# Two experts in the two banks of a score buffer in the second layer, and the last norm's root begun from the logarithm

### What does this kernel compute?

```python
def _moe(x, rw, rb, w1, b1, w2, b2):            # second layer, D = 128, FF = 512, E = 8
    xf = x.reshape(T, D)
    router_weights = jax.nn.softmax(xf @ rw + rb, axis=-1)
    topw, topi = jax.lax.top_k(router_weights, K)
    topw = jax.nn.softmax(topw, axis=-1)
    combine = jnp.zeros((T, E), xf.dtype).at[jnp.arange(T)[:, None], topi].add(topw)
    h = jax.nn.gelu(jnp.einsum('td,edf->etf', xf, w1) + b1[:, None, :], approximate=False)
    eo = jnp.einsum('etf,efd->etd', h, w2) + b2[:, None, :]
    out = jnp.einsum('etd,te->td', eo, combine)
...
x = _layernorm(x + _moe(x, router_w, router_b, e_w1, e_b1, e_w2, e_b2), ln3_g, ln3_b)   # (x - m) / sqrt(v + 1e-5) * g + b
```

### Which lines change?

The first products of the second layer's experts go by turns, two experts each, to the first and the second bank of the score buffers. An `fc1` of expert 2 and later waits for the Gelu of four wide steps before it rather than of two. In ORDER the gates' transpose and bias product stand at other places, with one `fc2` and one `fc1` exchanged. The root of the last norm is computed as that of the four norms in BY_LOG: ScalarE takes a logarithm and an exponential, VectorE follows with one Newton step in place of an integer first guess and three steps. ScalarE's set of tables is changed back for it.

```diff
--- before.py
+++ after.py
@@ -43,7 +43,7 @@
 ROW_BV, ROW_BO, ROW_LN = 0, 4, 8
 NROW = 14
 ROOT_GUESS, NEWTON = 0x5F3759DF, 3
-BY_LOG = [("sa",), ("ctx",), ("ln1",), ("ln2",)]
+BY_LOG = [("sa",), ("ctx",), ("ln1",), ("ln2",), ("ln3",)]
 EXP_TABLES, GELU_TABLES = "natural_log_exp_and_others", "gelu_and_others"
 PRING = 6
 RAW = 2
@@ -143,7 +143,7 @@
     fill 4; max 3 0 1 *2; mcols 3 0 1; av 3 0 0; oev 3 0 0; fill 2; mt 3 0 1; fill 3; unit 3 0 1 *2; fill 5;
     av 3 0 1; oev 3 0 1; otr 3 0 0; otr 3 0 1; fill 4; aturn 3 0; fill 3; oproj 3 0; norma ln2; normb ln2; normc ln2;
     resid 4 0; fill 20; turn ln2; fill 4; route 1 0; rsoft 1 0; fc1 1 0 *2; rgate 1 0; fc1 1 0 *2; fc2 1 0 *2;
-    fc1 1 0 *2; fc2 1 0; fc1 1 0; gturn 1 0; fc2 1 0 *2; gbias 1 0; fc1 1 0; fc2 1 0 *3; norma ln3; normb ln3; final
+    fc1 1 0 *2; fc2 1 0 *2; gturn 1 0; fc1 1 0; fc2 1 0; fc1 1 0; gbias 1 0; fc2 1 0 *3; norma ln3; normb ln3; final
 """
 
 
@@ -357,9 +357,13 @@
             nq = 128 * q_tiles(a)
             return [(g * nq, nq, COL_BQ + a * NG + 2 * gp + g, (COL_BQ_LO - COL_BQ, COL_LO_Q)) for g in range(2)]
 
-        def hidden(t, L, c):
-
-            return t[:, c // 2, (c % 2) * 256:(c % 2 + 1) * 256] if L == 0 else t[:, 0, c * 128:(c + 1) * 128]
+        def hidden(t, L, c, part=0):
+
+            return t[:, c // 2, (c % 2) * 256:(c % 2 + 1) * 256] if L == 0 else t[:, part, c * 128:(c + 1) * 128]
+
+        def part_of(t, L):
+
+            return t // 2 % 2 if L == 1 else 0
 
         block = ctx.enter_context(nc.Block())
 
@@ -577,7 +581,7 @@
                     if t >= PRING:
                         wait_p_used(act, t)
                     for c in range(NC):
-                        dst, src = hidden(P[t % PRING], L, c), hidden(ps_sc[t % 2], L, c)
+                        dst, src = hidden(P[t % PRING], L, c), hidden(ps_sc[t % 2], L, c, part_of(t, L))
                         ins = act.activation(dst, src, ACT.Gelu, bias=col(COL_B1 + (L * E + e) * NC + c))
                     ins.then_inc(wide_done, 1)
                 elif s[0] == "oev":
@@ -864,14 +868,9 @@
                         pe.wait_ge(expert_loaded[e], 32)
                         if e == 0:
                             wait_done(pe, ("turn", "ln2"))
-                    if t >= 2:
-                        pe.wait_ge(wide_done, t - 1)
-                    else:
-
-                        for o in EARLY[2 * t:2 * t + 2]:
-                            wait_done(pe, o)
+                    pe.wait_ge(wide_done, t - 1 if L == 0 or e < 2 else t - 3)
                     for c in range(NC):
-                        dst, m = hidden(ps_sc[t % 2], L, c), slice(c * 128, (c + 1) * 128)
+                        dst, m = hidden(ps_sc[t % 2], L, c, part_of(t, L)), slice(c * 128, (c + 1) * 128)
                         if L == 0:
 
                             n = slice(h * HT * 128, (h + 1) * HT * 128)
```

### What did one profiled run look like?

One profiled execution on the slowest core, in us unless ns is written; L12 is line 12 of the kernel. 1 busy time (PEld: TensorE's weight loads), 2 busy tenths in 40 slices (PEclk: granted clock), 3 DMA queues, 4 the chain that ended last, 5 costly groups with the idle time before them and its releaser, 6 DMA issues. The chain is left out here.

```text
span 254.0 us, 4905 instructions; the slowest of 8 cores (248.9 to 254.0 us)
## 1 busy us (share of the span) xinstructions
PE 226.1 (89%) x1784; PEld 186.2 (73%) x1784; DVE 158.5 (62%) x509; ACT 124.2 (49%) x247; POOL 44.9 (18%) x67
## 2 busy tenths in 40 slices
PE   5897899999999978879999999999888988787991
PEld 5873477667757645567999999999677668666991
DVE  5389999999887574856262536365696333535225
ACT  3391057657678563157682247371703752325750
POOL 3792520000435040015003000000000034001000
PEclk9998589999999995776999999999977999999998
DMA  6964750000020053000030022645300000000000
GB/s 139 270 171 99 218 182 0 3 1 3 3 83 1 3 182 87 0 3 0 4 103 4 10 72 95 169 112 135 73 3 0 0 3 0 3 0 5 0 0 10
DMA packets 7391, 14.28 MB, mean 56 GB/s; under 512 B 883, under 2 KB 1736, under 8 KB 7368
## 3 DMA queue, kind: packets, MB, share of 16 engines
q1 hardware_dynamic: 7368, 13.97, 20.0%
HBM read 12.86 MB, written 0.07 MB: 51 GB/s over the span
## 5 line engine op out<-in xcount | busy, mean ns | idle before, releaser
L571 ACT ACTIVATE P<-ps_sc 128x1024 f32<-128x1024 f32 (+2 forms) x46 | 43.5, 985 | 44.4 <-PE ps_sc L775 32.2
L1030 DVE TENSOR_REDUCE m_raw<-ps_ring 128x1 f32<-128x512 f32 (+1 forms) x96 | 53.0, 595 | 7.3 <-PE ps_ring L713 4.0
L581 ACT ACTIVATE P<-ps_sc,cols 128x256 f32<-128x256 f32 (+1 forms) x96 | 33.8, 444 | 23.2 <-PE ps_sc L880 18.5
L893 PE MATMUL ps_ring<-w,P 128*128 128x128 f32 x320 | 38.3, 275 | 0.0
L893 PEld LDWEIGHTS ps_ring<-w,P 128*128 128x128 f32 x320 | 36.9, 192 | 0.3
L703 PE MATMUL ps_ring<-k_m,q 128*128 128x512 f32 x64 | 27.1, 499 | 1.8 <-DMA k_m<-k_st 0.5
L1174 DVE SCALAR_TENSOR_TENSOR x<-ps_ring,comb,x 128x128 f32<-128x128 f32 x39 | 12.2, 347 | 23.8 <-PE ps_ring L893 23.8
L528 ACT ACTIVATE hi_part<-ps_ring,cols 128x256 fp32r<-128x256 f32 (+2 forms) x40 | 17.5, 524 | 10.4 <-PE ps_ring L663 9.3
L775 PE MATMUL ps_sc<-q,k_m 128*128 128x256 f32 x128 | 21.2, 294 | 0.5 <-DVE q L1065 0.5
L775 PEld LDWEIGHTS ps_sc<-q,k_m 128*128 128x128 f32 x128 | 19.2, 197 | 3.2 <-DVE q L1065 1.1
L805 PE MATMUL ps_of<-P,v_aug 128*32 128x256 f32 (+1 forms) x384 | 21.2, 348 | 0.0
(11 more groups left out here) (163 smaller groups left out, 387.2 us busy)
## 6 DMA issues: line engine op xcount, KB each, us to landing
w<-in_w SPq DMA_DIRECT2D x24, 256.0 KB, 3.6
watt<-in_watt SPq DMA_DIRECT2D x4, 512.0 KB, 5.0
w_raw<-in_w SPq DMA_DIRECT2D x8, 256.0 KB, 3.5
k_m<-k_st SPq DMA_DIRECT2D x8, 128.0 KB, 2.4
rows<-in_rows SPq DMA_DIRECT2D x1, 896.0 KB, 9.6
watt<-in_watt SPq DMA_DIRECT2D x4, 128.0 KB, 5.2
w_raw<-in_mask SPq DMA_DIRECT2D x2, 256.0 KB, 9.5
x<-in_x SPq DMA_DIRECT2D x1, 256.0 KB, 3.4
```

The costliest lines, as they stand in the source:

```text
L571: act.activation(P[t % PRING][0:p, :, 0:w], ps_sc[t % 2][0:p, :, 0:w], ACT.Exp, scale=float(HD) ** -0.5, **hidden_keys).then_inc(wide_done, 1)
L581: ins = act.activation(dst, src, ACT.Gelu, bias=col(COL_B1 + (L * E + e) * NC + c))
L893: ins = pe.matmul(bank[:, i * 128:(i + 1) * 128], hidden(P[t % PRING], L, c)[:, i * 128:(i + 1) * 128], w, start=c == 0, stop=c == NC - 1)
L1030: dve.tensor_reduce(raw[:, t, g, j:j + 1], bank[:, 0:S if a == 0 else S // HALVES], AX.X, ALU.max).then_inc(bank_done, 1)
```

### How fast was the old version?

| what | value |
|---|---|
| time, median of 3 runs | 256.65 us |
| the profiled execution: its time | 256.07 us |
| the profiled execution: span of its slowest core (core 4) | 254.0 us |
| spans of the eight cores | 248.9 to 254.0 us |
| mean granted clock of core 4, of all cores | 0.929, 0.929 to 0.961 |
| busy share of the span: TensorE, VectorE, ScalarE, GpSimd | 89%, 62%, 49%, 18% |
| table load of ScalarE ahead of the second layer's Gelus, at 232.53 us | 1.28 us |
| granted TensorE clock in each 2 us from 232 to 252 us | 1.00 |

### What happened to the run time?

Run time went down by 1.0%.

| | before | after |
|---|---|---|
| time, median | 256.21 us (4 runs, 254.43 to 268.63) | 253.29 us (4 runs, 251.82 to 253.79) |
| ratio to before, 95% interval | 1 | 0.9900 (0.9866 to 0.9934) |
| the same pair once more, side by side | 255.57 us | 253.11 us, ratio 0.9895 (0.9851 to 0.9938) |
| profiled execution: time, span of its slowest core | 256.07 us, 254.0 us (core 4) | 253.66 us, 251.9 us (core 0) |
| granted clock of that core | 0.929 | 0.925 |

The kernel is 1.0% faster, 2.6 to 2.7 us by the two ratios. It was run in two sessions, each beside its own runs of the kernel before; the medians of the times take in every execution, while the ratios and the mean spans leave out those in which one half of the chip's cores ran disturbed.

The account below looks back on a forecast made before the run. It took the last 20 us to be bound by TensorE, with VectorE's last norm behind its products. Removed wait 1.9 us plus root 0.9 us gave 2.8 us, from 256.65 to 253.8 us, range 251.6 to 256.3 us.

Parts of the forecast that it names:

- Removed wait: TensorE at the experts' first products: the 1.55 us hole before expert 2 and 0.37 us wait for Gelu 1 go, 1.9 us.
- the Gelus are ahead of their readers: Experts, after the hole: Gelu 0 is done when the products end near 235.35 us, and later Gelus come before their readers.
- The root: Last norm, end of moments to last instruction: 2.01 us becomes 1.12 us, as in ln2 by the logarithm; saves 0.9 us.
- The added table load is hidden: ScalarE after the last Gelu, ending near 245.3 us: the 1.28 us load is over before the moments near 247.7 us.
- The exchanged steps move nothing on the path: Order of steps in the experts: the exchange moves no work off or onto the path.
- The slower side: TensorE's last stretch: clock 0.7 over 13 us of products costs 5.6 us, giving 259.5 us; slower by over 2%: chance 0.02.
- The sum: Whole kernel: 1.9 + 0.9 = 2.8 us, about 1.1%, from 256.65 us to 253.8 us.

### Why was the prediction right?

**The main cause of the measured gain is that TensorE's wait ahead of expert 2's first product is gone.** It had to wait since ScalarE was late: ScalarE loads its Gelu table for 1.28 us, from 1.0 us after the first products begin, and the product of expert 2 was to go into the buffer that Gelu 0 was reading, so it began 1.55 us after TensorE had run out of work. With a second bank it goes elsewhere and need not wait. With the banks alone, on the old order and the old root, the time from the first product to the last scaling fell from 20.14 to 18.35 us on six of eight cores and the kernel's time by 0.66% (0.31% to 1.01%), 1.7 us. With banks and new order it was 18.35 or 18.36 us on all eight.

- **Removed wait: 1.55 us of hole plus 0.37 us of a second wait, that of expert 3's products for Gelu 1, 1.9 us in sum.** Measured 1.79 us. Both waits went. The prediction said that from then on the Gelus are ahead of their readers, and this step was off by a little: the first block of sixteen products by the second weights took 1.93 us instead of 1.79, since those of expert 1 wait for Gelu 1. 1.55 + 0.37 - 0.14 = 1.78 us.
- **The root: 0.9 us**, sized by an earlier norm of the same kernel that already took the logarithm. Measured 0.90 us (2.20 to 1.30 us from the moments' last instruction to the last scaling), with the whole change and with the root alone. The row of the same instructions elsewhere in the trace, 1.12 us from the end of the moments to the last scaling, came out at 1.11 us here.
- **The added table load is hidden.** It was: the load ended 1.79 us before the logarithm started in the whole change, and 1.17 us with the root alone. On the load's cost the Trainium skill, "ScalarE: Activation LUTs", section "What ACT_TABLE_LOAD costs", has 1283 ns for the load and about 1380 ns of drain with it. The trace agrees with the first figure, 1.28 us. It shows no drain around it: the exponential ahead of the experts ended at 233.08 us, the load ran from 233.10 to 234.38 us, and the first Gelu began at 234.39 us. Here the measurement decides: 1.3 us for a switch.
- **The exchanged steps move nothing on the path.** With the new order alone the time from the first product to the last scaling stayed at 20.14 us (kernel time ratio 0.9979, 0.9941 to 1.0017), and on top of the banks it changed nothing (18.35 us either way).
- **The slower side: TensorE without its hole gets a lower clock.** It did not come about in the whole change (clock 1.00 through the experts on 16 of 16 cores), and with the same hole filled with useless products it didn't either. With the banks alone two of eight cores ran the rest of the experts at 0.81 from 234 us on and needed 20.2 and 20.1 us, so the danger was real though its price, 1.8 us, was a third of the 5.6 us that I had put on it. That price took 0.7 for a level, after slices of the profile; in the traces these slices are stretches at 1.00 and at 0.50 by turns. That the filled hole caused the fall to 0.81 is not shown, and the eight cores with useless products in the hole, all at 1.00, speak against it; what did cause it stays open.
- **The sum: 1.9 + 0.9 = 2.8 us, 253.8 us.** Measured 2.69 us in the trace, 253.29 us, ratio 0.990 (0.9866 to 0.9934). Of the 0.5 us between the forecast and the measured time, 0.1 us is the oversized removed wait and 0.4 us the reference: the 256.65 us of the kernel before were a median of three runs, and with a fourth it is 256.21 us. In the later sessions the kernel before took 255.7 and 255.6 us. That the absolute time came so near is in part luck.

A reader who looks only at the time of the slowest core could not have split the gain: the root alone gave a ratio of 0.9909 (0.9868 to 0.9950) and the banks alone 0.9934 (0.9899 to 0.9969), though in the trace the root is worth half as much. With the root alone only 2 of 64 core spans had a mean granted clock of 0.932 or less, beside 29 of 232 in the kernel before, and such cores are the slowest ones; that part of its time is not shown to come from the edit.

### What carries over to other kernels?

When an engine waits for a buffer that a late consumer still reads, look first for memory in the same buffer that this stage leaves idle: the second layer used half of each score buffer, and two banks by turns gave two more steps of lead at no cost. How much it gives can be read beforehand, as the idle time ahead of the waiting instruction, less what the next reader then waits for. Filling a hole pays only by work that the path needs; twelve useless products in the same hole gave nothing. And where a chain of small instructions is to be replaced, find the replacement elsewhere in the same trace and take its length from there, then check that its table load fits behind the last use of the old table.

### What did the runs show of the hardware?

- **The granted clock had a third value.** It was 1.00 (2.4 GHz) nearly throughout, 0.50 (1.2 GHz) for some microseconds at a time, and 0.81 on cores 6 and 7 in the run with the banks alone, from 234 us to the end of their products. On both cores TensorE had been fully busy for 4 us and more when the clock fell, as it was on cores that stayed at 1.00. Eight products took 1.07 us at 0.81 and 0.89 us at 1.00, a factor of 1.20. The Trainium skill, "TensorE: Matmul & The Clock Gate", Part 1 on the clock gate, tells of such a third state, 13/16 of the clock or 1.95 GHz, which a limit on the current sets for a whole die. The value agrees. That it takes the whole die isn't seen here: cores 4 and 5 of the same die stayed at 1.00 to the end of their products.
- **What makes a core the slowest lies before the change.** After the change, core 0 was the slowest. Its clock was 0.50 for 37.5 us in all before its first product of the experts, the last time from 221.7 to 228.6 us (windows of its trace: busy us of PE, PEld, DVE, ACT, POOL, then the clock):

```profile
222.00:224.00 2.00, 2.00 (x13) 1.82 (x11) 0.00 (x0) 1.11 (x2) 0.00 (x0) 0.50 0.00 0
224.00:226.00 2.00, 1.92 (x20) 1.19 (x20) 0.39 (x3) 0.28 (x1) 0.00 (x0) 0.50 0.00 0
226.00:228.00 2.00, 2.00 (x10) 1.79 (x9) 0.60 (x5) 0.28 (x1) 0.00 (x0) 0.50 0.00 0
```

  Its first product of the experts began at 232.09 us. That of core 7, at 0.50 for 34.1 us and without the late fall, began at 231.34 us, and that of core 4, at 0.50 for 20.5 us, at 227.19 us; from there core 0 and core 4 needed the same 17.45 us. Over the 64 cores of the eight traces the two figures go together with a correlation of 0.92; that the falls are the cause of the late start is not tested by any run. So the profiled spans of before and after, 254.0 and 251.9 us, differ by 2.1 us although each core gained 2.7.
- **Writing one bank while another of the same buffer is read cost the reader nothing.** The four instructions of Gelu 0 took 367, 359, 368 and 376 ns (core 4 before, core 0 after), before with TensorE idle beside them, after with TensorE writing the second bank of the same buffer. The median of all 32 Gelu instructions rose from 368 to 380 ns, but not through the banks: in a row without a pause each record is some 8 ns longer than the one ahead of it, and the rows are longer after the change.
